# Conv, attention and FFN tower on one core: ScalarE takes the squares ahead of its side work in every step

## The edit

In each step of the loop, ACT takes the squares right behind the exponential, and its part of the side task comes last. What waits for what is not changed, nor is any other engine's program.

```diff
                 i = group * E + e
                 for n in range(STEPS):
                     exp_t(i, n)
+                    squares(i, n)
                     for tk in STEP[n]:
                         task("body", i, tk)
-                    squares(i, n)
```

## What the kernel has to compute

```python
h = tok(x)                                   # embedding, 6 x (conv, a * sigmoid(g), residual), linear
attn1 = softmax(q1 @ k1.T * scale)           # [heads, 1024, 1024]
attn2 = softmax(q2 @ k2.T * scale)
# statistics over windows of 4 query rows: mean, std, row max, row min of attn1 and attn2
alpha = sigmoid(relu(relu(stats @ gw1 + gb1) @ gw2 + gb2) @ gw3 + gb3)
h = h + ((alpha * attn1 + (1 - alpha) * attn2) @ v) @ Wo
h = h + gelu(gelu(x_attn @ fc1.T + b1) @ fc2.T + b2) @ next_w.T ...   # the FFN, one expert a sequence
```

## Baseline

| what | before |
|---|---|
| median of 3 executions | 6219.46 us (6215.16 to 6226.12) |
| profiled execution: its time, its span | 6222.71 us, 6220.9 us |
| PE busy | 5358.0 us (86%) |
| DVE busy | 5269.0 us (85%) |
| ACT busy | 5204.4 us (84%) |
| POOL busy | 2416.1 us (39%) |
| chain that ended last | PE 56%, DVE 15%, issue 13%, ACT 9%, POOL 3% |

### Profiler output for the unedited kernel

How to read it: one execution, slowest core, us unless ns; L and a number is a source line. 1 busy time by engine, 2 the same in 40 slices (tenths; PEclk the granted TensorE clock), 3 DMA queues, 4 the chain that set the end, 5 groups by cost and what they waited for, 6 DMA issues and landing times.

```text
span 6220.9 us, 118934 instructions
## 1 busy us (share of the span) xinstructions
PE 5358.0 (86%) x34070; PEld 2480.7 (40%) x34070; DVE 5269.0 (85%) x6524; ACT 5204.4 (84%) x7937; POOL 2416.1 (39%) x4629
## 2 busy tenths in 40 slices
PE   6988989889897988989889898988989889898986
PEld 4443424334343443424334243443424334343443
DVE  1988889888898988889888898988889888898983
ACT  2988888889897888888888897888888889897984
POOL 6424344342433424344342433424344242433422
PEclk8999999999999999999999999999999999998997
DMA  1001010010101001010010101001010010101000
GB/s 37 19 20 27 18 28 19 20 27 23 25 19 29 18 21 27 18 28 19 20 27 23 25 20 29 18 21 27 17 30 19 20 27 22 25 20 28 19 21 13
DMA packets 165053, 142.11 MB, mean 23 GB/s; under 512 B 89196, under 2 KB 108268, under 8 KB 164140
## 3 DMA queue, kind: packets, MB, share of 16 engines
q1 hardware_dynamic: 159100, 124.09, 8.6%
q0 software_dynamic: 4352, 8.92, 0.7%
q10 hardware_dynamic: 816, 0.02, 0.0%
HBM read 21.26 MB, written 8.91 MB: 5 GB/s over the span
## 4 chain that ended last, share of the span: by engine, by line
PE 56%; DVE 15%; issue 13%; ACT 9%; POOL 3%; another core or an unknown queue 1%; SPq 1%; ACTq 1%; DMA 0%; DVEq 0%; POOLq 0%
PE ps_w L387 22%; PE ps_o L387 12%; PE ps_t L387 12%; PE ps_s L387 10%; DVE rowmin L713 7%; DVE negmax L708 5%; ACT junk L576 4%; ACT exps L582 1%; DVE bn L732 1%; DVE o_t L722 1%; ACT hpre L631 1%; SPq L329 1%; ACT L576 1%; ACT stage L586 1%
## 5 line engine op out<-in xcount | busy, mean ns | idle before, releaser
L708 DVE TENSOR_REDUCE negmax<-ps_s 128x1 f32<-128x1024 f32 x2048 | 2496.2, 1219 | 704.8 <-PE ps_s L387 598.6
L576 ACT ACTIVATE junk<-ps_s,negmax 128x1024 bf16<-128x1024 f32 x2048 | 2292.7, 1119 | 302.1 <-DVE rowmin L713 283.8
L713 DVE TENSOR_REDUCE rowmin<-ps_s 128x1 f32<-128x1024 f32 x2048 | 2487.5, 1215 | 0.0
L582 ACT ACTIVATE exps<-ps_t 128x1024 f32<-128x1024 f32 x2060 | 2117.7, 1028 | 342.7 <-PE ps_t L387 234.9
L387 PE MATMUL ps_s<-kst,qst 96*128 96x512 bf16 x4096 | 1301.1, 400 | 554.5 <-ACT junk L576 498.1
L387 PE MATMUL ps_o<-exps,v_cur 128*32 128x256 f32 x16512 | 1387.2, 409 | 158.0 <-DVE o_t L722 128.5
L387 PE MATMUL ps_t<-qst,kst 99*128 99x512 bf16 x4120 | 1308.2, 401 | 84.6 <-ACT exps L582 62.3
L387 PE MATMUL ps_w<-xc,cw 128*128 128x256 f32 x4704 | 1194.8, 391 | 0.0
L387 PEld LDWEIGHTS ps_w<-xc,cw 128*128 128x128 f32 x4704 | 924.8, 197 | 220.8 <-issue 12.6
L387 PEld LDWEIGHTS ps_s<-kst,qst 96*128 96x128 bf16 x4096 | 346.5, 101 | 1138.6 <-ACT junk L576 884.1
L387 PEld LDWEIGHTS ps_o<-exps,v_cur 128*32 128x32 f32 x16512 | 333.6, 110 | 1118.5 <-issue 613.4
(11 more groups left out here) (178 smaller groups left out, 4141.0 us busy)
## 6 DMA issues: line engine op xcount, KB each, us to landing
qst<-part SPq DMA_DIRECT2D x1542, 32.0 KB, 2.0
kst<-part SPq DMA_DIRECT2D x1542, 32.0 KB, 2.0
qst<-mrow SPq DMA_DIRECT2D x1028, 1.5 KB
out_dram<-z SPq DMA_DIRECT2D x17, 512.0 KB, 3.2
fc1s<-in_fc_w SPq DMA_DIRECT2D x17, 256.0 KB
fc2s<-in_fc_w SPq DMA_DIRECT2D x17, 256.0 KB
cw<-in_conv_w SPq DMA_DIRECT2D x1, 2304.0 KB
att<-in_table,idx POOLq DMA_INDIRECT x136
```

Source lines behind the costliest of these rows:

```text
L576: nc.scalar.activation(junk[:, n % 2, :], ps_s[:, n % 2, :], ACT.Exp, bias=negmax[:, r, t:t + 1], accum_out=sumsq[:, r, t:t + 1]).then_inc ...
L582: nc.scalar.activation(exps[:, n % RING, :], ps_t[:, :, :].rearrange("p c q -> p (c q)"), ACT.Exp, scale=0.5).then_inc(s_exp, 1)
L708: nc.vector.tensor_reduce(negmax[:, r, t:t + 1], ps_s[:, n % 2, :], axis=AX, op=ALU.max, negate=True)\
L713: nc.vector.tensor_reduce(rowmin[:, r, t:t + 1], ps_s[:, n % 2, :], axis=AX, op=ALU.min)\
```

## Measured

Run time went up by 8.3%.

| what | after |
|---|---|
| median of 8 executions | 6733.7 us (6723.16 to 6740.87); before on the same chip 6217.43 us |
| ratio after to before | 1.0828, 95% interval 1.0816 to 1.0840 |
| profiled execution: its span | 6718.9 us (before 6220.9 us) |

The kernel is slower by about 516 us. The prediction was 6515 us with a range up to 6650 us: right in the direction, too small by 219 us.

What follows compares the result with a forecast made beforehand. PE was taken to set the pace where side work runs; late bank copies cost 13.4 and 9 us an iteration, about 360 us over 16, less some 60 us given back: net about 300 us slower, 6515 us, range 6380 to 6650.

Steps and rivals of the forecast that it cites:

- The pair of an fc1 and a conv step: Alternating stretch: each fc1 and conv pair takes about 6.5 us instead of 5.25, costing 1.25 us each, eight per iteration.
- What makes the copy late: ACT's ps_w copy waits behind squares held by the row minimum; loop of scores, minimum, squares, copy, next side task: 6.5 us.
- The other neighbours: Some 43 other adjacent side tasks per iteration cost 0.2 us each, 9 us; two conv steps take 6.1 instead of 5.7.
- What was to come back: PE's wait for the squares shrinks by 1.3 us at each of three table switches (std, both gelus), some 60 us.

## Afterwards

### Why the prediction was right in direction and too small

**The main cause.** In the loop PE does all its side tasks (the convolutions, the FFN and small work that run beside the attention) into one PSUM bank, `ps_w`, and ACT empties it behind 83 of the 95 steps with such a task. ACT works in its program's order. The read that empties the bank now stands behind 1.1 us of squares and behind the row minimum that the squares wait for, and in 69 of 128 steps PE has its next side task one step later, which cannot start until that read is done. With the new order in these 69 steps alone the kernel took 448 us more (ratio 1.0712), with the new order in all the other steps only 62 us more; the whole change cost 516 us. PE's waits for ACT at this bank went from 9.7 to 328 us, while PE's idle time as a whole grew by 312 us; at the convolution matmuls alone the wait went from 0.0 to 202.1 us, and that of the weight loads ahead of them from 220.8 to 575.8 us. A kernel with a second bank for the side tasks was not run. The Trainium skill's page "PSUM — Partial Sum Buffer", section "Engine vs sequencer instructions", says that ScalarE's queue is a strict FIFO. The trace of the kernel after agrees: PE's fc1 matmuls had filled the bank by 3175.76 us, but the squares came first, waited for DVE until 3176.19 and took 1.11 us, and the fc1 copies behind them began at 3177.32.

**The pair of an fc1 and a conv step: right.** The prediction put such a pair of steps, in the stretch where convolution and FFN tasks alternate, at 6.5 us instead of 5.25; it took 6.41. Over the whole stretch 10.4 us of an iteration were lost against 13.4 forecast, so this term was 48 us too high over the 16 iterations. Three of the pairs were at 5.7 to 5.8 us before, since DVE's work at the end of a unit lies in them, and had more room. The copies that the prediction read as falling within the row minimum began 0.28 us before its end and ended 0.55 us behind it; its sum does not use this.

**What makes the copy late: only partly right.** The prediction named one loop, over scores, row maximum and minimum on DVE, squares, copy and the next side task. With the minimum cut to an eighth of its columns the new order still cost 333 us; with the squares cut to an eighth, and the full wait for the minimum, 207 us. The two add to 540, close to the 516, so the squares' own 1.1 us looks like the larger part and the wait for the row minimum like the smaller. This split is rough: each shortening also frees an engine elsewhere, and each of these four times is a single execution. There is a second loop, nearly as long, that the prediction overlooked: transposed scores on PE, exponential, squares, copy, next side task, scores and transposed scores two steps on. It holds no DVE work. With the short minimum ACT ran it back to back, and the pair took 6.11 us. In the pair of the kernel after that took 6.41 us, the fc1 step's squares waited only 0.20 us for the row minimum.

**The other neighbours: the term that was mis-sized.** Outside that stretch, the prediction gave each of 43 other side tasks that directly follow another 0.2 us, half of the excess of a steady loop over two conv steps (6.1 us in place of 5.7). That loop was sized too small. Timeline of the kernel after, three conv tasks in a row, and in the second fence the score tiles of the middle step in the kernel before:

```profile
3067.60 0.60 PE L387 MATMUL ps_s<-kst,qst 96*128 96x512 bf16 x2
...
3069.37 0.46 ACT L586 ACTIVATE va<-ps_w,cb 128x256 f32<-128x256 f32 x1
...
3069.89 1.16 PEld L387 LDWEIGHTS ps_w<-xc,cw 128*128 128x128 f32 x6 [1.08 <-ACT va L586]
...
3071.29 0.60 PE L387 MATMUL ps_s<-kst,qst 96*128 96x512 bf16 x2
...
3072.61 1.27 PEld L387 LDWEIGHTS ps_w<-xc,cw 128*128 128x128 f32 x6
...
3074.12 0.60 PE L387 MATMUL ps_s<-kst,qst 96*128 96x512 bf16 x2
```

```profile
2848.27 0.60 PE L387 MATMUL ps_s<-kst,qst 96*128 96x512 bf16 x2
...
2851.11 0.60 PE L387 MATMUL ps_s<-kst,qst 96*128 96x512 bf16 x2
```

The second task's weights stood 1.08 us and its step took 3.69 us where it took 2.84; the third task found the bank free, and its step took 2.83 us. So two conv steps lost 0.84 us together, where 0.4 was forecast, and all of it in the first. Over 44 such steps 17.9 us were lost in an iteration, 0.41 us each, where 9 us were forecast: 0.65 us in each of the 14 that come first in a run of side tasks, 0.30 us in each of the other 30. That is about 140 us of the 219 that were missing.

**What was to come back: nothing did.** The prediction took 1.3 us back at each of three table switches (std and both gelus), about 60 us in all, from PE's waits for the squares. The nine steps around them lost 1.9 us in an iteration instead, so this term makes another 93 us of the 219. Two of the nine also wait for the bank; but with the new order only in the steps that have no side task of PE behind ACT's read, where the bank costs nothing, the nine steps gained only 0.2 us. PE's wait for the squares did fall, from 498.1 to 281.1 us, but its wait for the exponential rose from 62.3 to 283.8 us. In the nine steps alone the one fell from 178.5 to 12.9 us and the other rose from 0 to 180.0. Timeline of the kernel after around the first gelu, and in the second fence PE's wait at the same gelu in the kernel before:

```profile
3218.62 0.23 ACT L576 ACTIVATION_READ_ACCUMULATOR junk<-ps_s,negmax 128x1 f32 x1
3218.86 1.28 ACT L631 ACT_TABLE_LOAD   x1
3219.55 0.59 PE L387 MATMUL ps_s<-kst,qst 96*128 96x512 bf16 x2
...
3220.16 3.89 ACT L631 ACTIVATE hpre<-hpre 128x1024 f32<-128x1024 f32 x4
...
3224.07 1.28 ACT L582 ACT_TABLE_LOAD   x1
3225.36 1.02 ACT L582 ACTIVATE exps<-ps_t 128x1024 f32<-128x1024 f32 x1
...
3226.44 1.03 PE L387 MATMUL ps_t<-qst,kst 99*128 99x512 bf16 x2 [5.74 <-ACT exps L582]
```

```profile
2987.14 1.04 PE L387 MATMUL ps_s<-kst,qst 96*128 96x512 bf16 x2 [5.63 <-ACT junk L576]
```

PE gets one score tile further during the gelu, and then stands 5.74 us at the transposed scores, which need the exponential behind the gelu; before, it stood 5.63 us at the scores, which needed the squares. ACT holds both, so it is ACT that sets the length of this stretch in either order.

**What is left.** The 62 us that the new order cost in all the other steps come mostly from the last 15 steps of an iteration. The trace suggests why: ACT's reads of the query and key projections come later, POOL's split of them too, and DVE waits 2.8 us where it waited 1.0 us for the maxima that POOL prepares. A lower granted clock may be the larger part: the mean granted clock of that kernel was 0.923 against 0.937 before, and of the 61 us between the two spans PE was busy for 49.5 and idle for 11. No run separates the two. Of the 219 us that the prediction missed, some 30 were not traced to any step.

### What to carry to other kernels

In an engine that works in order, put first what frees a resource that another engine needs next, and last what has the most slack: here one bank for side tasks was needed a step later, a half of the score tiles two steps later. Before moving an operation, list for each thing that it releases who waits for it and how long that one can wait; and close the loop through every engine, also through those that the moved operation does not itself wait for. A wait that shrinks is a gain only if the one who waited has nothing else to wait for in the same step.

### What the runs showed of the hardware

PE's granted clock fell at some of the new waits. Windows of the kernel after, a stretch near the end of an iteration (PE, PEld, DVE, ACT, POOL busy us, granted clock, DMA share, GB/s):

```profile
3353.00:3358.90 5.90, 5.69 (x25) 3.62 (x26) 3.84 (x7) 2.85 (x5) 3.54 (x4) 0.50 0.02 6
```

The granted clock is 0.50 there, 1.2 of 2.4 GHz, after waits of PE for ACT of 1.28 and 1.11 us in the 14 us ahead of it and during a third of 1.03 us, and PE's pair of score matmuls took 1.06 us in place of 0.60. In 11 of 16 iterations the steps 113 to 126 (of 0 to 127) held 8.7 to 10.2 us at this level and took 41.6 to 42.1 us; in the other five they held 3.4 us and took 39.8 us. So these eleven are about 2.1 us longer each, some 23 us of the 516, an estimate of what the lower clock adds there. Over the whole kernel the mean granted clock was 0.931 after and 0.937 before, which makes some 927 and 784 us at the lower level. Even if PE had worked through all of the 143 us more, they would be worth at most about 72 us of the 516 (an estimate).

A table switch on ACT cost hardly more than its load: in the timeline of the first gelu, the load began 0.01 us after the work ahead of it and the gelu 0.02 us after the load (3218.86, 1.28 us, 3220.16). The Trainium skill's page "ScalarE: Activation LUTs", section "What ACT_TABLE_LOAD costs", states about 1283 ns for the load, which the trace shows, and about 1380 ns more for a drain, 2.66 us in all; here the switch took 1.30 us.
